# Causal heads: the bias tile split in two float32r parts, the probabilities in lent residual space, and another order of TensorE's work in a step

### What does this kernel compute?

```python
scores = jnp.einsum('bhqd,bhkd->bhqk', q, k)
rel_idx = jnp.clip(pos[None, :] - pos[:, None], -MAX_REL_POS, MAX_REL_POS) + MAX_REL_POS   # 32
scores = scores + jnp.einsum('bhqd,qkd->bhqk', q, rel_emb[rel_idx])
scores = jnp.where(causal[None, None], scores, NEG_INF)
attn = jax.nn.softmax(scores, axis=-1)
ctx = jnp.einsum('bhqk,bhkd->bhqd', attn, v)
ctx = ctx + jnp.einsum('bhqk,qkd->bhqd', attn, rel)
...
```

### Which lines change?

The diagonal bias tile is no longer one float32 operand. VectorE rounds it to float32r (bias_hi), subtracts that from the tile in place (the rest, float32r too), and TensorE adds both with a float32r identity. VectorE does this for the two tiles of a step at a time, several steps ahead. For the space, the probabilities move into 17 tiles of the residual X, which are copied to memory in the stage before and brought back after the last head. In TensorE's step the three maxima blocks are issued in three places where there were two, and where score unit 2 has a bias, it follows score unit 1 directly.

```diff
+    k.XL = dram(k, "x_lent", (P, LENT, D))
+    k.x_back = k.nc.alloc_semaphore(name="x_back")
...
+LENT = 2 * (KT + 1) * P // D
...
+                sp.dma_start(k.XL[:, :, :], k.X[:, 0:LENT, :]).then_inc(x_lent, 16)
...
-        bt = sb("bias", [P, 4, KT, BAND])
-        pT = sb("probs", [P, 2, KT + 1, P])
+        bt = sb("bias", [P, 4, KT, BAND], F32R)
+        bh = sb("bias_hi", [P, KT, P], F32R)
+        identR = sb("ident", [P, P], F32R)
+        pT = k.X[:, 0:LENT, :].rearrange("p a d -> p (a d)").rearrange("p (r t c) -> p r t c", r=2, c=P)
...
+                sp.wait_ge(pv_done, PVC + NH * NSTEP)
+                sp.dma_start(k.X[:, 0:LENT, :], k.XL[:, :, :]).then_inc(k.x_back, 16)
...
                         if diagonal:
-                            last = nc.tensor.matmul(k.psum[:, b, at:at + P], bt[:, q, t, REL:BAND], k.ident[:, :],
-                                                    start=False, stop=True, skip_group_check=True)
+                            for part in (bh[:, t, :], bt[:, q, t, REL:BAND]):
+                                last = nc.tensor.matmul(k.psum[:, b, at:at + P], part, identR[:, :],
+                                                        start=False, stop=True, skip_group_check=True)
                         else:
-                            last = nc.tensor.matmul(k.psum[P - REL:P, b, at:at + REL], bt[:, q, t, 0:REL],
+                            last = nc.tensor.matmul(k.psum[P - REL:P, b, at:at + REL], bt[:, q, t, 0:REL].bitcast(F32),
                                                     k.ident[:, 0:REL], start=False, stop=True, skip_group_check=True)
...
                 def open_step(i, q, n):
-                    if n == 0:
-                        pe.wait_ge(bt_loaded[q], 16 * (i // 4 + 1))
+                    pe.wait_ge(bias_lo, i * NSTEP + n + 1)
                     score(i, q, n, 0)
...
                         if more:
                             open_step(*after)
-                        for ahead, h, p in maxima[:2]:
+                        for ahead, h, p in maxima[:1]:
                             far(i + ahead, h, p)
                         if more:
                             bias(*after[1:], 0)
+                        for ahead, h, p in maxima[1:2]:
+                            far(i + ahead, h, p)
+                        if more:
+                            biased = len(unit_bias(UNITS[after[2]][2])) > 0
                             score(*after, 1)
+                            if biased:
+                                score(*after, 2)
                             bias(*after[1:], 1)
-                            score(*after, 2)
+                            if not biased:
+                                score(*after, 2)
+                            bias(*after[1:], 2)
                         for ahead, h, p in maxima[2:]:
                             far(i + ahead, h, p)
-                        if more:
-                            bias(*after[1:], 2)
                         weighted(i, q, n)
                         if left and n == ROW_STEP:
...
+                def pair_of(tiles, n):
+                    return tiles[:, n:KT - n:KT - 1 - 2 * n]
+
+                def upper(i, q, n):
+                    dve.wait_ge(pv_done, PVC + (i - 1) * NSTEP + n + 1)
+                    src = pair_of(bt[:, q, :, REL:BAND], n).bitcast(F32)
+                    nc.vector.tensor_copy(pair_of(bh, n), src).then_inc(bias_hi, 1)
+
+                def lower(i, q, n):
+                    dve.wait_ge(bias_hi, i * NSTEP + n + 1)
+                    src = pair_of(bt[:, q, :, REL:BAND], n)
+                    nc.vector.tensor_tensor(src, src.bitcast(F32), pair_of(bh, n).bitcast(F32),
+                                            ALU.subtract).then_inc(bias_lo, 1)
+
+                def split_of(i, q, n):
+                    return (i, q, n + NSTEP - 2) if n < 2 else (i + 1, (q + 1) % 4, n - 2)
...
                         far(i + ahead, h, p)
+                        if at % 3 == 1 and (left or at < 6):
+                            upper(*split_of(i, q, at // 3))
+                        if at % 3 == 2 and (left or at < 6):
+                            lower(*split_of(i, q, at // 3))
...
                 lower(0, 0)
+                dve.wait_ge(k.x_back, 16)
```

More of the change, by code:

```diff
@@ L1028, in qkv_causal_stage @@
         s_t = [sem(f"rel_stored{r}") for r in range(2)]
+        x_lent = sem("x_lent")
         NU = 4
@@ L1064, in _ @@
                 looped_ahead(sp, NBLK, blockwise)
+                sp.wait_ge(x_lent, 16)
                 for u in range(NU):
@@ L1924, in heads_causal_stage @@
         const = sem("const")
+        bias_hi, bias_lo = sem("bias_hi_made"), sem("bias_lo_made")
         s_ready = sem("s_ready")
@@ L1984, in load_bias @@
                     src = heads[bass.ds(i, 1), 0:P * KT * BAND].rearrange("a (r t c) -> (a r) t c", r=P, c=BAND)
-                    sp.dma_start(bt[:, q, :, :], src).then_inc(bt_loaded[q], 16)
+                    sp.dma_start(bt[:, q, :, :].bitcast(F32), src).then_inc(bt_loaded[q], 16)
                 def load(i, q):
@@ L2206, in open_step @@
                 def open_step(i, q, n):
-                    if n == 0:
-                        pe.wait_ge(bt_loaded[q], 16 * (i // 4 + 1))
+                    pe.wait_ge(bias_lo, i * NSTEP + n + 1)
                     score(i, q, n, 0)
-                pe.wait_ge(const, 3)
+                pe.wait_ge(const, 4)
                 for p in range(SEG):
@@ L2305, in _ @@
                 nc.vector.memset(skew_rows[:, HALF_ROW:HALF_ROW + 1], 0.0)
+                nc.vector.tensor_copy(identR[:, :], k.ident[:, :]).then_inc(const, 1)
                 nc.vector.tensor_scalar(negI[:, :], k.ident[:, :], -1.0, None, ALU.mult).then_inc(const, 2)
@@ L2334, in far @@
                             last = nc.vector.tensor_tensor_reduce(band_tile(n, side)[:, c0:BAND], k.psum[:, b + side, c0:BAND],
-                                                                  bt[:, q, t, c0:BAND], 1.0, -3e38, ALU.add, ALU.max,
+                                                                  bt[:, q, t, c0:BAND].bitcast(F32), 1.0, -3e38, ALU.add, ALU.max,
                                                                   mx[:, r, t, 2:3])
@@ L2361, in _ @@
                 spread(0, 1)
-                dve.wait_ge(const, 3)
+                dve.wait_ge(const, 4)
                 for p in range(SEG):
@@ L2374, in _ @@
                 spread(3, 1)
+                for n in range(NSTEP - 2):
+                    upper(0, 0, n)
+                for n in range(NSTEP - 2):
+                    lower(0, 0, n)
                 def body(i, q, left):
@@ L2385, in body @@
                         tops(i + 1, (q + 1) % 4)
+                        for n in range(len(segment(q, left)) // 3, NSTEP):
+                            upper(*split_of(i, q, n))
+                            lower(*split_of(i, q, n))
+                    if left == 0:
+                        for n in range(2):
+                            upper(*split_of(i, q, n))
+                            lower(*split_of(i, q, n))
                 full_heads_loop(dve, body)
```

### What did one profiled run look like?

One profiled execution on the slowest core, in us unless ns is written; L12 is line 12 of the kernel. 1 busy time (PEld: TensorE's weight loads), 2 busy tenths in 40 slices (PEclk: granted clock), 3 DMA queues, 4 the chain that ended last, 5 costly groups with the idle time before them and its releaser, 6 DMA issues. The chain is left out here.

```text
span 4353.9 us, 82206 instructions
## 1 busy us (share of the span) xinstructions
PE 3818.7 (88%) x27424; PEld 2264.9 (52%) x27424; DVE 2985.4 (69%) x5544; ACT 2333.7 (54%) x4361; POOL 825.8 (19%) x904
## 2 busy tenths in 40 slices
PE   6796689999999999987797886489999999996799
PEld 5685534434433444435687555346566566663455
DVE  7575689999998999947675547466666566662433
ACT  2253248888888888871254222145556566564222
POOL 5344400000000000003544405312112122120000
PEclk8898869999999999997898998689999899998799
DMA  5364823323233332213455204866767677652400
GB/s 88 69 202 141 220 31 44 49 34 49 39 43 42 41 49 37 31 43 82 65 171 172 61 18 139 197 182 185 181 171 185 164 187 188 175 140 68 132 18 29
DMA packets 217679, 453.26 MB, mean 104 GB/s; under 512 B 57018, under 2 KB 129722, under 8 KB 200506
## 3 DMA queue, kind: packets, MB, share of 16 engines
q1 hardware_dynamic: 180026, 358.80, 35.4%
q0 software_dynamic: 37248, 89.24, 7.7%
HBM read 272.59 MB, written 182.63 MB: 105 GB/s over the span
## 5 line engine op out<-in xcount | busy, mean ns | idle before, releaser
L1799 DVE TENSOR_REDUCE full_tops<-psum 128x1 f32<-128x1024 f32 x1024 | 1246.9, 1224 | 99.4 <-PE psum L1692 88.1
L1755 ACT ACTIVATE full_probs<-psum 128x512 f32<-128x512 f32 x2048 | 1111.9, 595 | 206.7 <-PE psum L1659 141.6
L2268 ACT ACTIVATE causal_probs<-psum 128x512 f32<-128x512 f32 (+3 forms) x1280 | 640.6, 533 | 404.2 <-PE psum L2140 232.7
L2319 DVE TENSOR_REDUCE causal_tops<-psum 128x1 f32<-128x1024 f32 (+7 forms) x704 | 586.8, 858 | 116.0 <-PE psum L2191 115.9
L1672 PE MATMUL psum<-full_probs,full_vh 128*32 128x256 f32 (+1 forms) x7936 | 657.8, 404 | 6.7 <-POOL full_vh L1641 5.1
L1692 PE MATMUL psum<-full_k,full_q 48*128 48x512 f32 x2048 | 528.5, 513 | 40.1 <-DVE full_negident L1792 23.6
L1659 PE MATMUL psum<-full_q,full_k 49*128 49x512 f32 x2048 | 445.0, 409 | 19.0 <-ACT full_probs L1755 13.2
L1692 PEld LDWEIGHTS psum<-full_k,full_q 48*128 48x128 f32 x2048 | 197.6, 190 | 476.1 <-issue 360.8
L2140 PE MATMUL psum<-causal_q,causal_k 49*128 49x512 f32 (+3 forms) x1280 | 410.6, 454 | 12.6 <-ACT causal_probs L2268 8.3
L2191 PE MATMUL psum<-causal_k,causal_q 48*128 48x512 f32 (+4 forms) x1152 | 328.1, 417 | 70.0 <-DVE causal_tops L2334 32.6
L2170 PE MATMUL psum<-causal_probs,causal_vh 128*32 128x384 f32 (+3 forms) x3712 | 346.3, 436 | 1.2 <-ACT causal_probs L2268 1.2
(11 more groups left out here) (252 smaller groups left out, 5844.7 us busy)
## 6 DMA issues: line engine op xcount, KB each, us to landing
causal_bias<-bias_tiles SPq DMA_DIRECT2D x32, 1280.0 KB, 6.3
band_scores<-xn POOLq DMA_DIRECT2D x256, 160.0 KB, 4.6
moe_w_raw<-in_moe_w SPq DMA_DIRECT2D x44, 768.0 KB, 5.9
full_q<-qk_split SPq DMA_DIRECT2D x192, 128.0 KB, 6.1
full_k<-qk_split SPq DMA_DIRECT2D x192, 128.0 KB, 7.4
causal_q<-rot_parts SPq DMA_DIRECT2D x192, 128.0 KB, 5.3
causal_k<-rot_parts SPq DMA_DIRECT2D x192, 128.0 KB, 6.3
slot_outputs<-moe_y SPq DMA_DIRECT2D x42, 512.0 KB, 3.2
```

The costliest lines, as they stand in the source:

```text
L1755: nc.scalar.activation(pT[:, kt % 4, n * BLK:(n + 1) * BLK], k.psum[:, bank(q, u), :], ACT.Exp).then_inc(p_ready, 1)
L1799: nc.vector.reduce_max(mx[:, q % 2, u // 2, u % 2:u % 2 + 1], src, AX_X).then_inc(m_free, 1)
L2268: nc.scalar.activation(dst, k.psum[:, bank(q, u), 0:(hi - lo) * P], ACT.Exp).then_inc(p_ready, 1)
L2319: last = nc.vector.reduce_max(mx[:, r, t, entry:entry + 1], both[:, off:off + hi - lo], AX_X)
```

### What were the times without the change?

| | |
|---|---|
| median of 3 runs | 4368.12 us (4347.64 to 4401.84) |
| profiled execution | 4355.46 us |
| its span | 4353.9 us |
| mean granted TensorE clock | 0.918 |
| TensorE busy | 3818.7 us (88%) |
| VectorE busy | 2985.4 us (69%) |
| ScalarE busy | 2333.7 us (54%) |
| GpSimd busy | 825.8 us (19%) |

### Faster or slower?

New time over old: 1.0094, so slower.

The changed kernel takes 4416.09 us (median of 26 runs, 4374.2 to 4508.39) against 4360.17 us before (26 runs, 4337.12 to 4430.1): the ratio is 1.0094, 95% interval 1.0066 to 1.0123, so it is slower by about 0.9%. A later comparison gave 4418.95 against 4349.51 us, ratio 1.0143 (1.0087 to 1.02). The profiled execution took 4404.89 us.

A forecast was written before the change was run, and what follows sets the result against it. The prediction took TensorE to bound the causal heads. Savings of 27 us (split diagonal), 14 (scores together) and 15 (smoother waits), less 8 for returning X, made 48 us less: 4320 us, range 4265 to 4372.

The forecast's parts named there:

- That TensorE sets the time in the heads: In the 32 causal heads TensorE is busy for 983 of 1000 us, VectorE for 618.
- The price of the split diagonal: Diagonal bias as two float32r matmuls of 128 columns: 0.37 us, saving 0.05 us on each of 512 diagonals, 27 us.
- Scores 1 and 2 run together, about 0.15 us saved, 96 times: In the three steps with three biased units, running these scores together saves 14 us in all.
- Smoother waits from the spread maxima, 15 us: In TensorE's steps in the heads, smoother waits on scores and maxima may bring another 15 us.
- VectorE stays below TensorE: VectorE's copy (0.29 us) and subtraction (0.35) per step add about 5 us per head on 22, still below TensorE.
- The forecast's way to end slower: VectorE's added passes hold the two maxima slots; TensorE waits 0.4 us in each of 256 steps: about 4415 us.
- The other side, the drain belonging to the number format: If draining between matmuls comes from changing number format, not tile shape, far more is saved: 4260 us.
- The lent X, 8 us: Returning X after the heads delays the projection's start; the transfer takes 14 us, of which 8 are counted.

The follow-up runs named there:

- The split alone: Changed kernel with TensorE's whole order as before the change and the first splits early: 4333.98 us, ratio 0.9961; again on another chip 4355.68 us, ratio 0.9996.
- The spread alone: Kernel before the change with only the maxima in three places, scores 1 and 2 apart, bias float32, nothing lent: 4326.25 us, ratio 0.9949.
- split and spread: Changed kernel with first splits early and scores 1 and 2 apart: 4372.77 us, ratio 1.0056; again on another chip 4370.58 us, ratio 1.0048.

### Why was the prediction wrong?

The forecast was 4320 us, 48 less than before; the kernel takes 4416.09 us, about 0.9% more than before (1.43% in a later comparison). Two causes of about the same size turned a gain into a loss. One is TensorE's order in three of the eight steps: scores 1 and 2 as a pair, with both biases between score 2 and the last maxima block. With that undone alone the kernel took 4374.6 us (4364.43 for the kernel before on that chip), and a head at full clock 32.79 us instead of 33.94, which over 32 heads is 37 us. The other is a lower mean TensorE clock, 0.9059 against 0.9166, worth about 40 us.

- **That TensorE sets the time in the heads: right.** It is busy for 988 of 1000 us after the change.
- **The price of the split diagonal, 0.37 us for 0.42: right.** The weight loads lie 0.37 us apart. The saving was put at 27 us (512 times 0.05 is 26). The split alone, in TensorE's order of before, shortened a head from 33.68 to 32.88 us, 26 us over 32 heads, and that kernel took 4333.98 against 4349.71 us of the kernel before on its chip.
- **"Scores 1 and 2 run together, about 0.15 us saved, 96 times": the step that failed.** It counted changes of tile shape and nothing else. Before the change the first piece of the last maxima block started together with score 2 and ran beside it; in the three steps concerned it now starts 1.16, 0.98 and 1.15 us after score 2, behind both biases, and TensorE spends 0.43 us on it alone before the weighting. Instead of saving 14 us this cost 37. The new order on the kernel before, without any split, lengthened a head from 33.68 to 34.33 us (1.0116 of before), so the split is no part of it. Score 2 also waits for a PSUM bank that ScalarE empties, but it starts 0.35 us after score 1, and two scores on the same rows with no such wait start 0.34 us apart, so that wait is not the cost. Whether the pairing itself or the place of bias 2 costs more was not taken apart.
- **Smoother waits from the spread maxima, 15 us: right in kind, too large.** The spread alone shortened a head to 33.37 us, 10 us less over 32 heads, and that kernel took 4326.25 against 4349.71 us. On top of the split it gave only 0.09 us per head (32.88 to 32.79), 3 us.
- **VectorE stays below TensorE: right.** Cast 287 ns (forecast 0.29 us), subtraction 418 ns (forecast 0.35). The forecast's way to end slower, VectorE holding the two maxima slots for 0.4 us in every step, did not happen: with the same VectorE work and the scores apart, the heads are shorter than before the change. That this way was priced at about 4415 us, next to what was measured, is chance (with the forecast's own 8 us for X it comes to 4422).
- **The other side, the drain belonging to the number format: not so.** From the weight load of a score of 128, 256, 384 or 512 columns to that of the diagonal bias behind it, the kernel before takes 0.25, 0.31, 0.37 and 0.43 us with a float32 bias, and the split alone, in the same order, the same four times with a float32r bias.
- **The lent X, 8 us: about right.** From the last head's output to its end the kernel took 372.5 us instead of 367.1, and no more was seen. This was not isolated.
- **Missed: the start.** The first splits stood in VectorE's program behind a copy that itself waits for a transfer, so TensorE stood 14.16 us before the first score. With the splits ahead of that wait, the first score came 10 us sooner (70.0 us after the first maxima block instead of 79.7). Read at the same clock the kernel is 12 us faster by it, and 6 us where the scores are apart. The clock also rose later into the heads, 41 us after the first score against 17 us before the change, but that is not shown to come from the wait: with a wait of 14.39 us and the scores apart it rose after 12 us, and with the spread alone and no wait after 39 us.
- **Missed: the clock.** The forecast took it as given. Over all runs the kernel before had a mean clock of 0.9166, the changed one 0.9059; the runs show 3.7 us for each 0.001, so that is about 40 us. On one chip, with the pair and the late start already undone, the kernel with split and spread ran at 0.9068 and took 4370.58 us, and without the spread at 0.9141 and took 4355.68 us, though its heads at full clock are 0.09 us longer; the kernel before had 0.9181. The split alone had 0.916 over 25 runs on two chips, the spread alone 0.919 over 13 on one.

The account at clock 0.915: 4364 before; split, spread and lent X together -22; the pair +32 (with the late splits left in, undoing it gave 38); the late first splits +12 (6 without the pair); so 4386, which is what the changed kernel reads there. The clock makes the rest, to a mean of 4420 against 4358 us.

Why the clock is lower with split and spread together than with either stays open. Low stretches are not idle ones: in the kernel before,

```profile
3110.00:3137.00 27.00, 26.20 (x218) 16.17 (x213) 17.83 (x53) 16.00 (x33) 4.29 (x6) 1.00 0.79 199
3139.00:3168.00 29.00, 27.31 (x121) 15.13 (x123) 10.37 (x27) 9.73 (x19) 4.41 (x6) 0.50 0.57 100
3170.00:3200.00 30.00, 30.00 (x241) 18.28 (x242) 20.81 (x61) 18.63 (x39) 6.75 (x10) 1.00 0.61 180
```

the engine was 97% busy at full clock, then ran 29 us at half, with half the matmuls, and came back. The Trainium skill, "TensorE: Matmul & The Clock Gate", section "What's actually happening", says that the gate follows how busy the engine has been lately, 1.2 GHz when idle and 2.4 GHz when busy. The stretch ahead of the heads agrees: from 2788 to 2855 us of the kernel before TensorE is busy for 21 us and its clock is 0.50. The drops inside the heads do not follow from it, and neither does the start of the heads in the changed kernel, where TensorE is busy for 40.2 of 40.5 us from 2876.5 us on and the clock stays at 0.50; there the measurement decides.

### What carries over to other kernels?

When matmuls are moved together to save a change of shape, ask of each one what runs beside it now, on the other rows of the array, and what the new order puts between the two. And idle time before a weight load is not a loss by itself: compare the starts of the matmuls with the same pair elsewhere, where nothing is waited for. Take a change of several parts apart even where it is one idea: here the split alone was 0.39% faster on one chip and level on another (0.9996), the spread alone 0.51% faster, and all together 0.9% slower (1.4% in a second comparison). And read the mean granted clock beside every time: kernels with shorter heads came out slower, and only a comparison at equal clock showed what the instructions themselves had gained.

### What was not expected of the hardware?

- The time of one and the same kernel follows its mean granted clock from run to run: the changed kernel took 4374.2 us at 0.919 and 4508.39 us at 0.884.
- Inside a stretch where TensorE was 94 to 100% busy the clock fell to half for 29 us and rose again.
- Two changes that each left the mean clock about as it was (0.916 and 0.919, before 0.917) lowered it together (0.906 over 24 runs on two chips).
- With TensorE busy for 40.2 of 40.5 us the clock stayed at 0.50, and in other traces it rose 12 to 39 us after the first score.
- A score of 49 rows and a maxima piece of 48 rows start within 0.01 us of one another; two scores on the same rows start 0.34 us apart.
- Two float32r matmuls of 128 columns in place of one float32 matmul take 0.37 us instead of 0.42.
